# Attention over a paged cache with four added layers: tokens split later, new weights through a second buffer, roots between gathers

## The diff under test

- Tokens: ScalarE makes the high part at step 7 in place of 6, VectorE the low part at step 8 in place of 6.
- Weights: the second third goes through the deltas' buffer `wq_in`, asked for as soon as the delta before is used; its second piece is split at step 7 in place of 3. The deltas of that round are loaded only after it.
- GpSimd does the first inverse root after the first sequence's gathers in place of after all four, and in the last round places the mixing matrices' gathers between the values' gathers.
- At the start VectorE computes the cosines' angles from the reduced sines' angles, splits the first third of weights ahead of the sines' angles, and makes the page rows later; the second tile's rope factors and second mask go into the first round, the first delta from step 6 to step 8 there.

```diff
-W_AT = ({1: (0, 1), 3: (2, 3)}, {1: (4, 5)})
+W_AT = ({1: (0, 1), 3: (2,), 7: (3,)}, {1: (4, 5)})
...
+        w_parts = [w_stage, w_stages[1], w_stage]
...
             def load_round(...):
                 load_tokens(m, i)
+                for load_part, g, part in first:
+                    load_part(g, part)
                 if kg is not None:
                     load_keys(m - 1, kg, ki, 0)
                 if store:
                     store_stream(m - 3, i + (TILES - 3))
-                load_deltas(m - 1)
+                if new is None:
+                    load_deltas(m - 1)
                 for load_part, g, part in early:
                     load_part(g, part)
...
                 load_rope(m, i)
-                for load_part, g, part in middle:
-                    load_part(g, part)
+                if new is not None:
+                    sp.wait_ge(s["w_lo_done"], new * (3 * HALVES) + 2 * HALVES)
+                    load_deltas(m - 1)
...
             def load_weights(g, part):
-                sp.wait_ge(s["w_lo_done"], g * (3 * HALVES) + part * HALVES)
-                sp.sem_inc(s["sync_waits"], 1)
                 if part == 0:
                     sp.wait_ge(s["wo_lo_done"], g * (WO_PARTS * HALVES))
-                    sp.sem_inc(s["sync_waits"], 1)
-                sp.dma_start(w_stage, t["wqkv"][bass.ds(g, 1), :, :, 512 * part:512 * (part + 1)].rearrange("a p k n -> p (a k) n")
-                             ).then_inc(s["w_parts"], 16)
+                elif part == 1:
+                    sp.wait_ge(s["dw_done"], g * TILES - 1)
+                else:
+                    sp.wait_ge(s["w_lo_done"], g * (3 * HALVES) + HALVES)
+                sp.sem_inc(s["sync_waits"], 1)
+                sp.dma_start(w_parts[part], t["wqkv"][bass.ds(g, 1), :, :, 512 * part:512 * (part + 1)].rearrange("a p k n -> p (a k) n")
+                             ).then_inc(s[f"w_part{part}"], 16)
...
-                load_round(g * TILES, 0, g - 1, TILES - 1, early=((load_weights, g, 1),), middle=((load_weights, g, 2),))
+                load_round(g * TILES, 0, g - 1, TILES - 1, first=((load_weights, g, 1),), early=((load_weights, g, 2),), new=g)
...
-            gather(1, True)
+            gather(1, range(1), True)
             inverse_root(1)
+            gather(1, range(1, BT), True)
             inverse_root(2)
             with po.Fori(2, ROUNDS) as n:
                 gather(n)
                 inverse_root(n + 1)
 
+            gather(ROUNDS, range(2))
...
-            gather(ROUNDS)
+            gather(ROUNDS, range(2, BT))
...
         @block.scalar
...
+            split_first_weights(2)
             sine(0)
-            split_first_weights(2)
+            sine(1)
...
-                    if i == 6 and ahead:
+                    if i == 7 and ahead:
                         split_tokens(n + 2)
...
         @block.vector
...
-            def reduce_angles(kind):
-                r = sines[kind]
-                chained(nc.vector.tensor_scalar(turns, ang, 1.0 / TWO_PI, 0.25 * kind, ALU.mult, ALU.add))
+            def round_turns():
+                chained(nc.vector.tensor_scalar(turns, ang, 1.0 / TWO_PI, None, ALU.mult))
...
+            def cosine_angles():
+                r = sines[1]
+                chained(nc.vector.tensor_scalar(turns, sines[0], TWO_PI / 4, -TWO_PI, ALU.is_gt, ALU.mult))
+                chained(nc.vector.scalar_tensor_tensor(r, turns, TWO_PI / 4, sines[0], ALU.add, ALU.add))
                 nc.vector.tensor_scalar(r, r, PI_F, -PI_F, ALU.min, ALU.max).then_inc(s["angles"], 1)
...
-            reduce_angles(0)
+            round_turns()
             split_tokens(0)
+            split_first_weights(0)
+            sine_angles()
+            cosine_angles()
+            split_first_weights(1)
             page_rows_and_lengths()
-            split_first_weights(0)
-            split_first_weights(1)
-            v.wait_ge(s["angles"], 1)
-            reduce_angles(1)
             split_first_weights(2)
...
+            normalise(0)
             v.wait_ge(s["mask_in"], 16)
-            for b in range(2):
-                set_mask(b, slice(b, b + 1))
-            normalise(0)
+            set_mask(0, slice(0, 1))
             split_tokens(1)
-            second_factors()
             take_queries(0)
...
                     if first and i == 0:
+                        set_mask(1, slice(1, 2))
+                        second_factors()
                         later_factors(0)
+                    if first and i == 1:
                         later_factors(1)
-                        v.wait_ge(s["ropes_made"], 3)
...
-                    if i == (6 if first else 1):
+                    if i == (PAIRS if first else 1):
...
-                    if i == 6 and ahead:
+                    if i == PAIRS and ahead:
                         split_tokens(n + 2)
```

More of the change, by code:

```diff
@@ L147, in build @@
         names = """consts_in angle_params params_in mask_in big_in rows_ready tabs_in xt_in w_in w1_in w2_in wo_in vnew_in wq_loaded
-            x_hi_done x_lo_done w_hi_done w_lo_done wo_hi_done wo_lo_done w_parts wo_parts ropes_made ropes_out rope_in stream_in acc_in acc_out x1_in ot_hi
+            x_hi_done x_lo_done w_hi_done w_lo_done wo_hi_done wo_lo_done w_part0 w_part1 w_part2 wo_parts ropes_made ropes_out rope_in stream_in acc_in acc_out x1_in ot_hi
             pool_waits vector_waits sync_waits act_waits kv_in0 kv_in1 kv_in2 kv_in3 kv_used0 kv_used1 kv_used2 kv_used3 zeroed
@@ L166, in build @@
                     kT[:, 2:4].rearrange("p b j n -> p (b j n)").rearrange("p (k n) -> p k n", k=KC)]
+        w_parts = [w_stage, w_stages[1], w_stage]
         ropes = [part.rearrange("p (t f d) -> p t f d", t=TILES // 2, f=4) for part in (wq_in[:].bitcast(F32), stage[:])]
         sines = [o_nat[:].rearrange("p h d -> p (h d)"), acc[:]]
-        angle_in = sc[:, 1, :]
+        angle_in = sc[:, 1, 0:D // 2]
+        norms = pT[:, 1, B * CH:B * CH + 2 * D]
         kT_tiles, vv_tiles = (b[:].rearrange(pat).rearrange("p (h t n) -> p h t n", h=2, t=WAVE)
@@ L227, in load_rope, with load_round @@
                 sp.dma_start(rope[:].rearrange("p f d -> p (f d)"), t["ropes"][:, bass.ds(i * (4 * D), 4 * D)]).then_inc(s["rope_in"], 16)
-            def load_round(m, i, kg, ki, store=True, load=True, early=(), middle=(), late=()):
+            def load_round(m, i, kg, ki, store=True, load=True, first=(), early=(), late=(), new=None):
                 load_tokens(m, i)
+                for load_part, g, part in first:
+                    load_part(g, part)
                 if kg is not None:
@@ L388, in inverse_root, with gather @@
                 po.tensor_tensor(rstd[:], varr[:], cols[:, 2:3].to_broadcast([P, NORMED]), ALU.pow).then_inc(s["rstd_done"], 1)
-            def gather(n, first=False):
-                for b in range(BT):
+            def gather(n, batches=range(BT), first=False):
+                for b in batches:
                     if not first:
@@ L431, in split_weights @@
             def split_weights(piece):
-                src = 256 * (piece % HALVES)
-                nc.scalar.copy(w_hi[:, :, 256 * piece:256 * (piece + 1)], w_stage[:, :, src:src + 256]).then_inc(s["w_hi_done"], 1)
+                part = w_parts[piece // HALVES][:, :, 256 * (piece % HALVES):256 * (piece % HALVES + 1)]
+                nc.scalar.copy(w_hi[:, :, 256 * piece:256 * (piece + 1)], part).then_inc(s["w_hi_done"], 1)
             def split_output_weights(piece):
@@ L440, in _ @@
             act.dma_start(small[:, 1, 0:TILES].bitcast(I32), t["pos_rep"]).then_inc(s["angle_params"], 16)
-            act.dma_start(angle_in[:, 0:D // 2], t["c_inv_freq"]).then_inc(s["angle_params"], 16)
+            act.dma_start(angle_in, t["c_inv_freq"]).then_inc(s["angle_params"], 16)
             act.dma_start(pages[:], t["pages"]).then_inc(s["pages_in"], 16)
@@ L445, in _ @@
             act.dma_start(cond_i[:], t["cond_rep"]).then_inc(s["params_in"], 16)
-            act.dma_start(angle_in[:, D:2 * D], t["q_norm_rep"]).then_inc(s["params_in"], 16)
-            act.dma_start(angle_in[:, 2 * D:3 * D], t["k_norm_rep"]).then_inc(s["params_in"], 16)
+            act.dma_start(norms[:, 0:D], t["q_norm_rep"]).then_inc(s["params_in"], 16)
+            act.dma_start(norms[:, D:2 * D], t["k_norm_rep"]).then_inc(s["params_in"], 16)
             def split_first_weights(part):
@@ L453, in sine @@
             def sine(kind):
-                act.wait_ge(s["angles"], kind + 1)
+                act.wait_ge(s["angles"], 1)
                 at = sines[kind]
@@ L503, in _ @@
             squares(0, 0)
-            sine(1)
             squares(0, 1)
@@ L537, in exponentials, with round_ @@
                                      scale=-1.0, accum_out=sums[:, i:i + 1]).then_inc(s["p_sb"], 1)
-            def round_(n, kg=None, ki=None, last=False, ahead=True, new=None, weights={}, output_weights={}):
```

(32 more changed lines are left out.)

## The computation

```python
q = einsum("bsd,ed->bse", x, Wq)          # 32 heads of 128; k and v: 8 heads
q, k = rope(rmsnorm(q, q_norm_w), pos), rope(rmsnorm(k, k_norm_w), pos)
k_all = concat([k_cache[block_table], k]); v_all = concat([v_cache[block_table], v])
scores = where(valid, einsum("bqhd,bkhd->bhqk", q, repeat(k_all, 4)) / sqrt(128), -1e30)
o = einsum("bhqk,bkhd->bqhd", softmax(scores), repeat(v_all, 4))
x = x + einsum("bse,de->bsd", o, Wo)
x = x + x @ weights[condition]            # 32x32 per sequence, over the tokens
W = weight + sum_i(scale_i * wscale_i * wq_i) + dot(scale, wzp)   # 32 integer matrices, "deltas"
x = x + x @ W.T + b
x = x + (x @ B[id].T) @ A[id].T
```

## The kernel as it stood

| | before |
|---|---|
| median of 3 runs | 1400.51 us (1398.53 to 1402.68) |
| profiled execution, its time and span | 1398.6 us, span 1396.8 us |
| granted TensorE clock, mean | 0.979 of full speed |
| TensorE matmul busy | 1290.3 us, 92% |
| VectorE busy | 782.4 us, 56% |
| ScalarE busy | 636.3 us, 46% |
| GpSimd busy | 673.1 us, 48% |
| chain that ended last | PE 76%, issue 6%, DVE 5%, ACT 5%, POOL 3%, DMA 3% |

### Its profile

The page is one execution under the profiler, slowest core; times in us unless marked ns, Lnnn a source line. Parts: engine busy times, 40 slices in busy tenths (PEclk is TensorE's granted clock), DMA queues, the critical chain, the costliest instruction groups (busy, mean ns, idle before and its releaser), DMA issues.

```text
span 1396.8 us, 31362 instructions
## 1 busy us (share of the span) xinstructions
PE 1290.3 (92%) x7602; PEld 1039.1 (74%) x7602; DVE 782.4 (56%) x1542; ACT 636.3 (46%) x1723; POOL 673.1 (48%) x718
## 2 busy tenths in 40 slices
PE   3589999997999999997999999997999999999898
PEld 2468888776887877876777887875877887888754
DVE  7565555545666555555665555555555555655422
ACT  4244544444564444454554444445454444454311
POOL 4264555454544545553455555543546555545500
PEclk9799999999999999998999999998999999999999
DMA  8576666675665666666666665566676556564611
GB/s 267 145 227 169 176 171 167 168 225 145 198 194 162 169 164 173 176 176 186 186 195 162 178 175 151 162 195 183 194 196 181 155 162 163 166 164 124 181 38 60
DMA packets 361775, 238.44 MB, mean 171 GB/s; under 512 B 309793, under 2 KB 314529, under 8 KB 356290
## 3 DMA queue, kind: packets, MB, share of 16 engines
q1 hardware_dynamic: 258336, 149.86, 37.1%
q0 software_dynamic: 24832, 67.27, 17.4%
q10 hardware_dynamic: 78530, 20.62, 6.5%
HBM read 220.79 MB, written 14.68 MB: 169 GB/s over the span
## 4 chain that ended last, share of the span: by engine, by line
PE 76%; issue 6%; DVE 5%; ACT 5%; POOL 3%; DMA 3%; ACTq 2%; SPq 0%; DVEq 0%; POOLq 0%
PE psum L1037 17%; PE psum L1052 13%; PE psum L1022 9%; PE psum L987 6%; PE psum L988 6%; PE psum L989 5%; PE psum L1093 4%; PE psum L1095 3%; PE psum L1094 3%; ACT probs_sb L536 2%; DVE sc_sb L814 2%; PE psum L1054 2%; POOL vv_sb L403 2%; PE psum L1138 2%; PE psum L1105 2%
## 5 line engine op out<-in xcount | busy, mean ns | idle before, releaser
L403 POOL DMA_INDIRECT vv_sb<-v,rows_now_sb x512 | 563.6, 1101 | 228.3 <-issue 123.8
L814 DVE CUSTOM_DVE_ANT_0 sc_sb<-psum,mask_sb 128x544 f32<-128x544 f32 x256 | 184.9, 722 | 303.3 <-PE psum L1054 286.9
L546 ACT COPY pT_sb<-psum 128x640 f32<-128x640 f32 x256 | 176.9, 691 | 301.8 <-PE psum L1022 163.6
L1052 PE MATMUL psum<-kT_sb,qT_sb 128*128 128x512 f32 x512 | 266.6, 603 | 28.1 <-DVE bias_sb L814 27.2
L1037 PE MATMUL psum<-vv_sb,pT_sb 128*128 128x128 f32 x2048 | 279.2, 280 | 6.9 <-DVE o_nat_sb L904 4.5
L1037 PEld LDWEIGHTS psum<-vv_sb,pT_sb 128*128 128x128 f32 x2048 | 252.0, 194 | 11.4 <-DVE o_nat_sb L904 7.6
L536 ACT ACTIVATE probs_sb<-sc_sb,bias_sb 128x544 f32<-128x544 f32 x256 | 192.9, 754 | 106.9 <-DVE bias_sb L814 106.9
L1022 PE MATMUL psum<-ident_sb,probs_sb 128*128 128x128 f32 x1280 | 192.5, 282 | 25.3 <-ACT probs_sb L536 25.3
L385 POOL TENSOR_SCALAR varr_sb<-ssq_sb 128x10 f32<-128x10 f32 x32 | 6.7, 209 | 394.8 <-ACT qrope_sb L489 394.7
L1054 PEld LDWEIGHTS psum<-kT_new_sb,qT_sb 128*128 128x128 f32 x512 | 98.4, 192 | 125.0 <-issue 125.0
L1022 PEld LDWEIGHTS psum<-ident_sb,probs_sb 128*128 128x128 f32 x1280 | 155.3, 156 | 31.7 <-ACT probs_sb L536 31.7
(11 more groups left out here) (128 smaller groups left out, 1718.6 us busy)
## 6 DMA issues: line engine op xcount, KB each, us to landing
kT_sb<-kT SPq DMA_DIRECT2D x1552, 32.0 KB
wq_in_sb<-wq SPq DMA_DIRECT2D x32, 1024.0 KB, 7.0
kT_sb<-kT ACTq DMA_DIRECT2D x496, 32.0 KB
stage_sb<-wqkv SPq DMA_DIRECT2D x10, 1024.0 KB, 7.0
x_in_sb<-xT SPq DMA_DIRECT2D x32, 256.0 KB
vv_sb<-v,rows_now_sb POOLq DMA_INDIRECT x512
acc_sb<-stream SPq DMA_DIRECT2D x32, 256.0 KB
stage_sb<-wo SPq DMA_DIRECT2D x8, 1024.0 KB, 6.7
```

The source lines that it names most:

```text
L403: po.indirect_dma_start(out=vv[:, b, c, :], out_offset=None, in_=t["v"], in_offset=bass.IndirectOffsetOnAxis(ap=rows_now[:, b, c:c + 1], a ...
L546: nc.scalar.copy(pT[:, j % 2, :], psum[:, 512 * PT:512 * PT + PCOLS]).then_inc(s["pt_sb"], 1)
L814: nc.vector.tensor_tensor_reduce(out=sc[:, i % 2, :], in0=psum[:, 512 * SC:512 * SC + KEYS], in1=mask[:, i // GH % 2, :], scale=-SCALE, sc ...
L1052: mm(bank(SC).rearrange("p (j k) -> p j k", j=NPP), qT[:, h, b, :], kT[:, b, :, PSIZE * h:PSIZE * (h + 1)], start=True, stop=True)
```

## Forecast, written ahead of the run

TensorE, busy 92% of the span, was taken to bound the kernel, so only its waits could be won: 20 (seams) + 12 (tokens) + 8 (start) = 40 us, so 1360.5 us; predicted 1360 us, between 1340 and 1384.

## Timing with the edit

New time over old: 0.9754, so faster.

| | before | after |
|---|---|---|
| median | 1401.6 us (4 runs, 1398.53 to 1403.6) | 1366.71 us (4 runs, 1365.73 to 1366.81) |
| ratio to before | | 0.9754, 95% interval 0.9738 to 0.9769 |
| profiled execution, span | 1396.8 us | 1365.0 us |
| TensorE matmul busy | 1290.3 us, 92% | 1291.4 us, 95% |
| granted TensorE clock, mean | 0.979 of full speed | 0.989 |

A forecast was written before the change was run, and what follows sets the result against it.

The forecast's parts named there:

- 20 us at the seams: Three seams: fetching the second third earlier and splitting one piece at step 3 gives back about 6.5 us each, 20 us.
- 12 us from the tokens: Each round: the token split moved behind the last masked score falls into VectorE's wait for the queries; 12 us.
- 8 us at the start: Start: earlier root wins nearly 9.93 us, earlier weight split some 3 us, rope factors and transfers take about 5 back.
- half of TensorE's wait for probabilities: Each round: half of TensorE's wait for probabilities, about 0.74 us a round and 25.3 us in all, goes; 12 us.
- the feared loss: Rival: token split's 0.56 + 0.69 us delays queries in 31 rounds, 39 us more, about 1411 us; slower given 0.03.
- the 13 us forecast: Start: root after the first four gathers wins nearly 9.93 us, the earlier weight split some 3 us.
- the rope factors and the transfers: First round: rope factors pushed into it, and its transfers, take about 5 us of the start's gain back.

## Review

### Why the prediction was right, and where its sizes were off

The forecast was 1360 us, from three sources: 20 us at the seams, 12 us from the tokens and 8 us at the start. The measured time is 1366.7 us, 34.9 us less than before: the direction and the three mechanisms were right, two of the three sizes were too large.

**The main cause is the earlier request for the second third of new weights, at the three seams between groups of heads.** Before, this third shared one staging buffer and stood in the queue behind the store of the round's output and the next deltas; at the first seam that output came at 305.71 us and the third was asked for at 307.20. ScalarE then waited 15.4 us for it over the three seams, and VectorE, which needs ScalarE's high part, held back the masked scores and with them TensorE, 8.4, 8.4 and 8.2 us. After the change ScalarE waits for that transfer at no seam, and TensorE 2.2, 2.3 and 2.1 us for the masked scores. ScalarE's idle time before these splits by what ended it (us, times), before and then after; "issue" is time without a wait that the profile shows:

```profile
  DMA stage_sb<-wqkv: 15.4, 3
  issue: 9.3, 6
```

```profile
  issue: 9.7, 6
```

The 3.80 us that VectorE still idles at the first seam end with ScalarE's part of the split, which begins at 304.06 us right behind its exponentials, without a wait. With the change at the seams undone, the second third again in the one staging buffer, behind the deltas and with both its pieces split at step 3, the kernel took 1385.8 us, 19.1 us more, with TensorE waiting up to 9.5 us at once. The forecast for this term was 20 us. The second buffer and the request that it lets come earlier are what counts, not the work moved away: with the buffer kept and both pieces split at step 3 the kernel took 1370.0 us, only 3.3 us more. Whether a better place in the queue, without the second buffer, would have done was not run. The trace of before bounds it: the one staging buffer is free only when VectorE has split the first third, at 304.05 us (301.69 + 2.36), so a request into it could come at most 3.2 us earlier than the one at 307.20.

**The tokens were worth 7 us, not 12.** The step that failed was the guess that half of TensorE's wait for probabilities, 0.74 us in a round, would go. In the traces it fell to 0.46 us in the same place, and a round became 0.27 us shorter (38.78 to 38.51 us). What holds the rest is not the tokens. An ordinary round, the end of its pairs on VectorE, ScalarE and TensorE, before:

```profile
165.68 0.69 DVE L628 TENSOR_TENSOR x_lo_sb<-x_in_sb,x_hi_sb 128x512 fp32r<-128x512 f32 x1 [0.59 <-ACT x_hi_sb L429]
166.28 0.72 DVE L814 CUSTOM_DVE_ANT_0 sc_sb<-psum,mask_sb 128x544 f32<-128x544 f32 x1
...
169.61 0.69 DVE L776 COPY qT_sb<-psum 128x512 f32<-128x512 f32 x1 [1.59 <-PE psum L1002]
```

```profile
167.04 0.75 ACT L536 ACTIVATE probs_sb<-sc_sb,bias_sb 128x544 f32<-128x544 f32 x1 [0.18 <-DVE bias_sb L814]
```

```profile
167.94 0.77 PE L1022 MATMUL psum<-ident_sb,probs_sb 128*128 128x128 f32 x5 [0.74 <-ACT probs_sb L536]
```

And the same place after:

```profile
161.18 0.69 ACT L558 COPY pT_sb<-psum 128x640 f32<-128x640 f32 x1 [1.05 <-PE psum L1041]
161.77 0.75 ACT L546 ACTIVATE probs_sb<-sc_sb,bias_sb 128x544 f32<-128x544 f32 x1
...
162.52 0.61 ACT L439 CAST x_hi_sb<-x_in_sb 128x512 fp32r<-128x512 f32 x1
```

```profile
160.71 0.72 DVE L831 CUSTOM_DVE_ANT_0 sc_sb<-psum,mask_sb 128x544 f32<-128x544 f32 x1 [0.61 <-PE psum L1073]
161.36 0.69 DVE L912 TENSOR_TENSOR oT_lo_sb<-psum,oT_hi_sb 128x512 fp32r<-128x512 f32 x1
...
163.15 0.69 DVE L640 TENSOR_TENSOR x_lo_sb<-x_in_sb,x_hi_sb 128x512 fp32r<-128x512 f32 x1 [0.70 <-ACT x_hi_sb L439]
...
164.34 0.69 DVE L795 COPY qT_sb<-psum 128x512 f32<-128x512 f32 x1 [0.50 <-PE psum L1021]
```

```profile
162.67 0.77 PE L1041 MATMUL psum<-ident_sb,probs_sb 128*128 128x128 f32 x5 [0.46 <-ACT probs_sb L546]
```

Before, VectorE reached the last masked score only behind the token split, with no wait for TensorE, and ScalarE's exponentials waited 0.18 us for it. Now the masked score waits 0.61 us for TensorE and the exponentials follow ScalarE's own copy of the transposes, which itself waits for TensorE: VectorE is out of the chain at this place, and by this trace its earlier readiness buys no more. The low part now fits into the wait for the queries, which was 1.59 us before and is 0.50 us here; so the feared loss, that the split would hold up the queries, did not come in an ordinary round. At the three seams it did: there VectorE splits the postponed piece of weights (321.59 us at the first) and then the tokens ahead of the queries, and TensorE waits 1.1 us for them at each, 3.4 us in all, where the kernel before has no such wait. With the tokens alone put back at step 6 the kernel took 1374.3 us, 7.6 us more, and an ordinary round 38.77 us; 7.4 us of the loss in its trace lie in the 27 ordinary rounds, while 2.6 us less at the seams, where the wait for the queries fell to 1.5 us, and 3.9 us more in the last round nearly cancel.

**The start gave 4.7 us, not 8.** Its first half was undervalued and its price too. The earlier root and weight split brought the first masked score 14.1 us forward (52.58 to 38.49 us), more than the 13 us forecast. But only 4.7 us were left when the second round added the first output; three kernels with this same start lie up to 3.2 us apart there (101.89 to 105.05 us), so the figure is rough. By the changed trace's lead at successive places: 12.2 us at the split of the output weights' first half (78.46 to 66.29), as the second tile's rope factors now lie inside the round; 11.8 us at the next round's first masked score (94.23 to 82.45); 7.5 us at its second (100.11 to 92.65), because VectorE had waited 5.58 us for the second half of the output weights, in place of 0.87; 4.7 us after the output projection, which ran in part at the low clock. The wait before and after:

```profile
96.81 2.36 DVE L637 TENSOR_TENSOR wo_lo_sb<-stage_sb,wo_hi_sb 128x1024 fp32r<-128x1024 f32 x2 [0.87 <-ACT wo_hi_sb L437]
```

```profile
89.74 2.36 DVE L650 TENSOR_TENSOR wo_lo_sb<-stage_sb,wo_hi_sb 128x1024 fp32r<-128x1024 f32 x2 [5.58 <-ACT wo_hi_sb L447]
```

The forecast named the rope factors and the transfers for this and counted 5 us; it took 9.4. The step it missed is an order: in the first round the first delta went from step 6 to step 8, the second deltas are asked for only when it is done, and the second half of the output weights stood behind them in the same queue: it was asked for at 80.25 us in place of 87.02, 6.8 us earlier, for work that came about 12 us earlier. With that one request moved ahead the kernel took 1360.7 us, 6.0 us less than the changed kernel, and 10.5 of the 14.1 us reached the first addition. So most of what was lost went to this order; the other 3.6 us were not tried by themselves. The place of the root is worth more than the start's gain: with the root alone put back behind all gathers the kernel took 1382.7 us, 16.0 us more. That is so because the changed kernel begins its gathers 5.6 us later than before (20.39 for 14.81 us).

**Not forecast:** the last round became 2.1 us shorter. In the trace of before TensorE waits 2.4 us there for gathered values, and in that of after it does not; the change puts half of these gathers ahead of the mixing matrices. This part was not tried by itself, and it brought the total nearer to the forecast by luck.

In sum, by the traces: 18.1 us at the seams, 6.9 in the ordinary rounds, 4.7 at the start, 2.1 in the last round, 31.8 in all.

### What to carry to other kernels

When a wait ends on a transfer, look at when it was asked for before pricing the work around it: here one request at each of three seams, made some 10 us earlier into a buffer that was free, was about half of the gain. Price an earlier engine only up to the next engine that limits: 0.46 of 0.74 us of a wait stayed because by then ScalarE's own copy set the time. And where a step is moved, follow what waits for its semaphore in an in-order queue: a delta moved by two steps held back a transfer that had nothing to do with it.

### What was not expected of the hardware

In these traces a short stop of TensorE costs more than itself. In the changed kernel it idles 4.76 us before the first output projection; the matmuls behind it, which had started 0.23 us apart, start 0.42 us apart, and go back to 0.23 us within the projection:

```profile
92.88 0.79 PE L1112 MATMUL psum<-wo_hi_sb,oT_hi_sb 128*128 128x512 f32 x1 [4.76 <-DVE oT_lo_sb L912]
93.47 0.63 PE L1113 MATMUL psum<-wo_lo_sb,oT_hi_sb 128*128 128x512 f32 x1
93.89 0.63 PE L1114 MATMUL psum<-wo_hi_sb,oT_lo_sb 128*128 128x512 f32 x1
...
99.16 0.40 PE L1112 MATMUL psum<-wo_hi_sb,oT_hi_sb 128*128 128x512 f32 x1
99.39 0.39 PE L1113 MATMUL psum<-wo_lo_sb,oT_hi_sb 128*128 128x512 f32 x1
```

The granted clock of 92.5 to 104 us is 0.73 on average, part of it at 1.2 GHz and part at 2.4 GHz; in the kernel where the stop was removed it is 1.00 throughout. The price is the step from 7.5 to 4.7 us of lead: the projection takes 8.37 us (92.88 to 101.25) in place of 5.69 before (100.28 to 105.97), 2.7 us on top of the wait. At the first seam even the 2.24 us of idle time that remain are followed by slow matmuls, five transposes in 1.31 us in place of 0.74; the granted clock of 304 to 314 us is 0.83. The matmuls of that pair take 4.44 us (309.78 to 314.22), those of the next pair, the same ones, 2.70 us:

```profile
309.78 1.47 PE L1071 MATMUL psum<-kT_sb,qT_sb 128*128 128x512 f32 x2 [2.24 <-DVE bias_sb L831]
...
311.32 1.31 PE L1041 MATMUL psum<-ident_sb,probs_sb 128*128 128x128 f32 x5
...
315.22 0.74 PE L1041 MATMUL psum<-ident_sb,probs_sb 128*128 128x128 f32 x5
```

The Trainium skill, "TensorE: Matmul & The Clock Gate", section "Wait — 56ns, not 53.3ns?", gives starts 426.7 ns apart for 512 columns at 1.2 GHz and 215.7 ns at 2.4 GHz; this trace agrees at the lower clock (0.42 us) and is a little slower at the upper (0.23 us).
